# Spreading the query and key rows of a window attention: 12 DMA transfers a strip in place of 24

## What was changed

The tile of parts is split in two. For q it holds upper and lower; for each group of 32 channels one transfer writes the upper part to rows 0 and 2 of each four (its source is broadcast over a dimension of 2, 64 KB written), and one writes the lower part to row 1; row 3 keeps its zero. For k the parts tile holds the four rows side by side (upper twice, lower, zero); ScalarE writes the upper part twice in one instruction, GpSimd zeroes the fourth part once, and one transfer for each group turns the 4 KB of each channel into four rows of 1 KB. The key transfers start after the lower part; the transfers that GpSimd issued for the first strip are gone.

```diff
--- before.py
+++ after.py
@@ -564,7 +564,8 @@
         wqk_upper = sbuf("wqk_upper", [128, 256], F16)
         wqk_lower = sbuf("wqk_lower", [128, 256], F16)
         qf, kf = sbuf("q1", [128, 512]), sbuf("k1", [128, 512])
-        parts = sbuf("qk_parts", [128, 2, 4, 512], F16)
+        q_parts = sbuf("q_parts", [128, 2, 2, 512], F16)
+        k_parts = sbuf("k_parts", [128, 2, 4, 512], F16)
         ncs = sbuf("const_scores", [128, 2, 4, 8])
         tmax = sbuf("tile_max", [128, 2, 8])
         nmax = sbuf("nmax1", [128, 4, 2, 8])
@@ -593,7 +594,7 @@
         q_upper, q_lower, k_upper, k_lower = sem("q_upper"), sem("q_lower"), sem("k_upper"), sem("k_lower")
         q_spread = [sem(f"q_spread_{n}") for n in range(2)]
         k_spread = [sem(f"k_spread_{n}") for n in range(2)]
-        k_first_spread = sem("k_first_spread")
+        fourth_zeroed = sem("fourth_row_zeroed")
         v_made, v_ready = sem("v_made1"), sem("v_ready1")
         cs_made, cs_ready = sem("const_scores_made"), sem("const_scores_ready")
         scores_made, tmax_ready, nmax_ready = sem("scores_made1"), sem("tile_max_ready"), sem("nmax_ready1")
@@ -624,9 +625,9 @@
         def exists(s, ahead):
             return not isinstance(s, int) or 0 <= s + ahead < STRIPS
 
-        def keys_spread(t, par):
-
-            return dmas_done(t, par, 2, 12) - (4 * 16 if par == 0 else 0)
+        def twice(part):
+
+            return part.unsqueeze(1).broadcast_to([32, 2, 512])
 
         def following(s, par, u):
 
@@ -640,18 +641,22 @@
 
                 wait(sp, scores_made, (t - 1) * TILES)
                 sp.sem_inc(sp_waited, 1)
-                for rows, order, upper, lower, done in (
-                        (qs, ((0, 0), (2, 0), (1, 1)), q_upper, q_lower, q_spread),
-                        (ks, ((0, 2), (1, 2), (2, 3)), k_upper, k_lower, k_spread)):
-                    wait(sp, upper, t + 1)
-                    for part_row, part in order:
-                        if part % 2 == 1:
-                            wait(sp, lower, t + 1)
-                        if part == 3 and isinstance(t, int) and t == 0:
-                            continue
-                        for tile in range(4):
-                            sp.dma_start(rows[part_row:128:4, par, tile, :], parts[32 * tile:32 * tile + 32, par, part, :]
-                                         ).then_inc(done[par], 16)
+                wait(sp, q_upper, t + 1)
+                sp.sem_inc(sp_waited, 1)
+                for tile in range(4):
+                    sp.dma_start(qs[0:128:2, par, tile, :], twice(q_parts[32 * tile:32 * tile + 32, par, 0, :])
+                                 ).then_inc(q_spread[par], 16)
+                wait(sp, q_lower, t + 1)
+                sp.sem_inc(sp_waited, 1)
+                for tile in range(4):
+                    sp.dma_start(qs[1:128:4, par, tile, :], q_parts[32 * tile:32 * tile + 32, par, 1, :]
+                                 ).then_inc(q_spread[par], 16)
+                wait(sp, k_lower, t + 1)
+                sp.sem_inc(sp_waited, 1)
+                for tile in range(4):
+                    sp.dma_start(ks[:, par, tile, :],
+                                 k_parts[32 * tile:32 * tile + 32, par, :, :].rearrange("p x n -> p (x n)")
+                                 ).then_inc(k_spread[par], 16)
 
             each_strip(sp, spread)
 
@@ -684,16 +689,12 @@
                                    ALU.subtract).then_inc(xc_lower_ready, 1)
                 wait(pool, q_upper, t + 1)
                 wait(pool, xc_lower_ready, t + 1)
-                pool.tensor_tensor(parts[:, par, 1, :], qf[:, :], parts[:, par, 0, :], ALU.subtract).then_inc(q_lower, 1)
+                pool.tensor_tensor(q_parts[:, par, 1, :], qf[:, :], q_parts[:, par, 0, :], ALU.subtract).then_inc(q_lower, 1)
                 wait(pool, k_upper, t + 1)
                 wait(pool, q_lower, t + 1)
-                pool.tensor_tensor(parts[:, par, 3, :], kf[:, :], parts[:, par, 2, :], ALU.subtract).then_inc(k_lower, 1)
-                if isinstance(t, int) and t == 0:
-                    pool.wait_ge(k_lower, 1)
-                    for tile in range(4):
-                        pool.dma_start(ks[2:128:4, par, tile, :], parts[32 * tile:32 * tile + 32, par, 3, :]
-                                       ).then_inc(k_first_spread, 16)
-
+                pool.tensor_tensor(k_parts[:, par, 2, :], kf[:, :], k_parts[:, par, 0, :], ALU.subtract).then_inc(k_lower, 1)
+
+            pool.memset(k_parts[:, :, 3, :], 0.0).then_inc(fourth_zeroed, 1)
             each_strip(pool, body)
 
         @block.tensor
@@ -784,10 +785,8 @@
                 unit = t * UNITS + u
                 beta, gp = u // 2, u % 2
                 if u == 0:
-                    wait(pe, q_spread[par], dmas_done(t, par, 2, 12))
-                    wait(pe, k_spread[par], keys_spread(t, par))
-                    if isinstance(t, int) and t == 0:
-                        pe.wait_ge(k_first_spread, 4 * 16)
+                    wait(pe, q_spread[par], dmas_done(t, par, 2, 8))
+                    wait(pe, k_spread[par], dmas_done(t, par, 2, 4))
                 wait(pe, below_ready, unit - 1)
                 if beta == 0:
                     for h2 in range(2):
@@ -1018,8 +1017,8 @@
 
             def query_upper(t, par):
                 wait(act, q_ready, t + 1)
-                wait(act, q_spread[par], dmas_done(t - 2, par, 2, 12))
-                act.activation(parts[:, par, 0, :], qf[:, :], ACT.Copy).then_inc(q_upper, 1)
+                wait(act, q_spread[par], dmas_done(t - 2, par, 2, 8))
+                act.activation(q_parts[:, par, 0, :], qf[:, :], ACT.Copy).then_inc(q_upper, 1)
 
             def keys(t):
                 wait(act, k_made, t + 1)
@@ -1028,10 +1027,9 @@
 
             def key_upper(t, par):
                 wait(act, k_ready, t + 1)
-                wait(act, k_spread[par], keys_spread(t - 2, par))
-                if isinstance(t, int) and t == 2:
-                    act.wait_ge(k_first_spread, 4 * 16)
-                act.activation(parts[:, par, 2, :], kf[:, :], ACT.Copy).then_inc(k_upper, 1)
+                wait(act, k_spread[par], dmas_done(t - 2, par, 2, 4))
+                act.activation(k_parts[:, par, 0:2, :], kf[:, :].unsqueeze(1).broadcast_to([128, 2, 512]), ACT.Copy
+                               ).then_inc(k_upper, 1)
 
             def values(t, par):
                 wait(act, v_made, t + 1)
```

## The computation

```python
x = gamma * softmax(q @ k.T) @ v + x                  # first attention, along rows
xw = windows(layernorm(x))                            # 256 windows of 64 tokens
q, k, v = heads(xw @ qkv_w.T + qkv_b)                 # 8 heads of 8 channels
out = softmax(q @ k.T * HD**-0.5 + bias) @ v          # second attention
xf = rfft(xw); xf = concat(xf.real, xf.imag)          # the same weights on the spectrum
outf = softmax(qf @ kf.T * HD**-0.5) @ vf
x = x + (out + irfft(outf)) @ proj_w.T + proj_b
x = x + gelu(layernorm(x) @ fc1_w.T + fc1_b) @ fc2_w.T + fc2_b
```

## The kernel as it stood

| what | value |
|---|---|
| time, median of 3 | 816.99 us (816.97 to 824.43) |
| profiled execution | 824.82 us, span 823.2 us |
| TensorE matmul busy | 733.3 us, 89% of the span |
| VectorE, ScalarE, GpSimd busy | 578.2, 472.3, 289.3 us |
| mean granted TensorE clock | 0.928 |
| transfers into q_rows, k_rows | 384 + 384, of 32 KB, median 1.9 us from issue to landing |
| loads of x_in | 32, of 128 KB, median 2.3 us to landing |
| ScalarE copy of 128x512 to float16 | 0.62 us |

### Profiler output for the unedited kernel

How to read it: one execution, slowest core, us unless ns; L and a number is a source line. 1 busy time by engine, 2 the same in 40 slices (tenths; PEclk the granted TensorE clock), 3 DMA queues, 4 the chain that set the end, 5 groups by cost and what they waited for, 6 DMA issues and landing times. The chain is left out here.

```text
span 823.2 us, 36151 instructions
## 1 busy us (share of the span) xinstructions
PE 733.3 (89%) x13142; PEld 566.5 (69%) x13142; DVE 578.2 (70%) x1480; ACT 472.3 (57%) x1003; POOL 289.3 (35%) x366
## 2 busy tenths in 40 slices
PE   8899994578889999999999999999999997869996
PEld 6566662347768787787878878778778886735453
DVE  2487877337667787787877878778777787766663
ACT  3355552346455575656665656657655664348885
POOL 6345563433242332332333232333243231015553
PEclk9799996559899999999999999999999999959999
DMA  3345553011111111111111111111111111002222
GB/s 91 74 107 114 115 118 73 26 42 47 46 47 40 51 43 51 42 46 51 47 46 51 43 51 42 46 51 46 51 46 43 51 42 49 3 0 50 50 49 58
DMA packets 97873, 44.02 MB, mean 53 GB/s; under 512 B 72296, under 2 KB 96744, under 8 KB 97832
## 3 DMA queue, kind: packets, MB, share of 16 engines
q1 hardware_dynamic: 94632, 40.15, 19.9%
q0 software_dynamic: 3200, 3.33, 1.8%
HBM read 9.81 MB, written 8.42 MB: 22 GB/s over the span
## 5 line engine op out<-in xcount | busy, mean ns | idle before, releaser
L1057 ACT ACTIVATE probs_t<-bank 128x512 f32<-128x512 f32 x256 | 139.5, 594 | 41.6 <-PE bank L817 41.0
L902 DVE TENSOR_TENSOR below_max<-bank,nmax 128x1024 f32<-128x1024 f32 x128 | 156.7, 1224 | 8.4
L833 PEld LDWEIGHTS bank<-v,probs_t 128*64 128x64 f32 x4096 | 130.4, 138 | 27.1 <-ACT probs_t L1057 12.8
L817 PE MATMUL bank<-consts_a_sb,below_max 128*128 128x128 f32 x1024 | 143.2, 285 | 5.6 <-DVE below_max L902 5.6
L833 PE MATMUL bank<-v,probs_t 128*64 128x18 f32 x4096 | 143.0, 213 | 1.9 <-ACT probs_t L1057 1.9
L886 DVE TENSOR_REDUCE nmax<-bank 128x16 f32<-128x1024 f32 x64 | 78.0, 1219 | 94.0 <-PE bank L804 93.9
L817 PEld LDWEIGHTS bank<-consts_a_sb,below_max 128*128 128x128 f32 x1024 | 120.8, 147 | 14.8 <-issue 5.7
L687 POOL TENSOR_TENSOR qk_parts<-q,qk_parts 128x512 f16<-128x512 f32 x32 | 36.9, 1154 | 173.5 <-ACT qk_parts L1022 173.5
L683 POOL TENSOR_TENSOR tokens_lower<-tokens_c,tokens_upper 128x512 f16<-128x512 f32 x32 | 37.1, 1158 | 156.0 <-ACT tokens_upper L1010 155.9
L890 DVE TENSOR_REDUCE tile_max<-bank 128x16 f32<-128x1024 f32 x64 | 77.9, 1217 | 11.0 <-PE bank L804 10.8
L804 PEld LDWEIGHTS bank<-k_rows,q_rows 32*64 32x64 f16 x4096 | 43.7, 109 | 30.7 <-issue 28.8
(11 more groups left out here) (136 smaller groups left out, 1399.3 us busy)
## 6 DMA issues: line engine op xcount, KB each, us to landing
q_rows<-qk_parts SPq DMA_DIRECT2D x384, 32.0 KB, 1.9
k_rows<-qk_parts SPq DMA_DIRECT2D x380, 32.0 KB, 1.9
x_in<-x_rows SPq DMA_DIRECT2D x32, 128.0 KB, 2.3
x_rows<-x SPq DMA_DIRECT2D x32, 128.0 KB, 2.4
out<-y SPq DMA_DIRECT2D x96, 32.0 KB
xw<-x_rows POOLq DMA_DIRECT2D x64, 32.0 KB, 2.3
xw<-x_rows SPq DMA_DIRECT2D x64, 32.0 KB
out<-y POOLq DMA_DIRECT2D x32, 32.0 KB, 2.0
```

Of the source, the lines that this page charges most:

```text
L817: last = pe.transpose(ps_pt[h2][:, n * 128:(n + 1) * 128], below[:, u % 2, h2, n * 128:(n + 1) * 128], K["ident"])
L833: last = pe.matmul(ps_o[64 * a:64 * a + 64, head * NV:(head + 1) * NV], probs_t[:, u % 2, h2, tile * 128 + a * N:tile * 128 + (a + 1) * N] ...
L902: dve.tensor_tensor(below[:, u % 2, :, :].rearrange("p h (n j) -> p (h n) j", j=N), ps_pair(u), nmax[:, u, :, :].rearrange("p h n -> p (h ...
L1057: act.activation(probs_t[:, u % 2, h2, :], ps_pt[h2], ACT.Exp).then_inc(probs_ready, 1)
```

## Measured

Change in run time: -5.1%.

The changed kernel takes 778.80 us (median of 4, 776.01 to 780.18), where the kernel before took 818.51 us (median of 4, one more execution beside those of the table above). The ratio is 0.949 with a 95% interval of 0.9459 to 0.952: about 40 us less. The profiled execution has a span of 774.4 us.

What follows compares the result with a forecast made beforehand. The prediction took the second attention to be bound by serial transfer issues and the clock losses after its stalls. Gains of 32 us in steady strips and perhaps 2 in early ones, counted as 25 from 816.99, gave 792 us, 783 to 806.

Steps and rivals of the forecast that it cites:

- chain over two strips: Second attention: queries of one strip, spread by 24 SyncE transfers, scores; two strips take 32.8 us, TensorE's work about 15.6 each.
- Issue time by size: SyncE's queue, second attention: issue time does not grow with size, so 12 issues cost 5 to 8 us instead of 15.
- issue time by rows written: Rival for SyncE's spreading transfers: 17.6 us of issues, 2.5 us more per two strips, 853 us; slower had chance 0.04.
- about 5 had been said: Second attention's last spread rows: they land some 5 us before they are wanted, even with the keys held.
- The clock: Second attention, 200 to 690 us: granted clock averaged 0.97, losses mostly following stalls; if they stayed, only 13 us returns.
- the discount: Whole kernel: unprofiled time 6 us under the profiled span, so some clock losses probably not recoverable; 25 us counted.
- 32 us for the stretch from 200 to 690 us: Second attention: 28.7 strips at 15.96 us take 458 us instead of 490, 32 less.
- 2 for the strips ahead of it: One or two early strips of the second attention might give 2 us more.
- The steady strip: Second attention after the change: TensorE's own work sets the strip, at 15.96 us.

## Looking back

### Why the prediction had the cause but not the size

The prediction was 792 us, 783 to 806, and the kernel took 778.80 us: the gain was 40 us where 25 were forecast.

**The cause.** Each strip's query and key rows were spread by 24 transfers that SyncE issued one after another, 0.63 us each, 15.1 us a strip. The prediction said that this serial issue time closes a chain over two strips (queries, issues, landing, scores) that is longer than TensorE's own work, and that fewer issues bring the chain under it. That is the main cause of the result. With only 4 of the 24 issues taken away (the upper part of q written to its two rows by one transfer) strips 5 to 30 (25 of the 32) took 393.90 us, the same as with the whole change (393.91) and 26.1 less than before (419.99). With the whole change and 6 transfers a strip that nothing reads added to the queue they took 393.90 us too. With 12 added, so 24 again, TensorE waited 2.05 us on average for k_rows in every second strip and the kernel took 1.040 of the time before. In these strips it is a threshold, not a price for each transfer: the gain is whole once the rows land before TensorE comes to them, and nothing follows from landing earlier.

**Issue time by size: right.** The prediction put 12 issues at 5 to 8 us, since a 128 KB load of another stage issued in 0.40 us. They take 7.67 us, near the upper end; each costs 0.61 to 0.63 us at 32, 64 or 128 KB. The rival that it priced at 853 us, issue time by rows written, is thereby refuted. The rows land 5.4 us before their use; about 5 had been said. ScalarE's double copy for the keys (1.04 us instead of 0.62) disappears in that slack: the kernel with the q transfers alone merged does without it, and its strips 5 to 30 are no shorter.

**The clock: mechanism right.** The prediction took the clock losses to follow the stalls. With TensorE's idle time filled by matmuls whose results are overwritten, and all 24 transfers in place, the granted clock of strips 5 to 30 went from 0.98 to 1.00 and they took 10.7 us less; the whole kernel took 0.9845 of the time before. Removing the wait itself gives the other 15.4 us. In the kernel before, eight 128x128 matmuls that began 0.9 us after a stall of 1.21 us took 2.08 us, against 1.16 us elsewhere: 1.8 times as long, where the two levels of the clock, 1.2 and 2.4 GHz, lie a factor of two apart. The Trainium skill, page "TensorE: Matmul & The Clock Gate", section "Part 1: The HAM clock gate", says that the throttled state is the default and that activity releases it. The traces agree in so far as more activity, the matmuls in the stall, kept the clock at 1.00.

**The step that failed: the discount.** From the rows the prediction had added up 32 us for the stretch from 200 to 690 us and 2 for the strips ahead of it. It then cut these 34 to 25, because the median time before (816.99) lay 6 us under the span of the traced execution (823.2), with the argument that some clock losses would not be there to be recovered. This was wrong. The medians fell by 39.7 us, more than the 34 before the cut. The clock losses are in the other executions too: the kernel with the wait filled took about 14 us less in the median of four, at a mean clock of 0.945 to 0.953 where seven executions of the kernel before had 0.925 to 0.937. And the difference was scatter: the traced execution took 824.82 us, and those seven took 817.72 to 827.09. Part of its excess lies in a stage that the change doesn't touch: the second attention's first transform started at 147.8 us in it, and at 142.7 to 145.3 us in the traces of the five other kernels (the first 50 us ran at a clock of 0.90 before and 0.97 in the changed kernel). A difference of span and median says nothing about which stage holds it.

**Terms that were too small.** The steady strip was taken as 15.96 us, from one strip of the kernel before. But its neighbour, 16.84 us with a wait of 1.21, needs only 15.63 without the wait, and in the changed kernel strips of 15.96 and 15.57 us alternate. The work that the kernel before did from 200 to 690 us takes 452.36 us there, where 458 were forecast: 37.6 us less, not 32. (The row gives the ends of that stretch in the changed kernel, its length and TensorE's busy time and matmuls.)

```profile
192.89:645.25 452.36, 446.43 (x9527) 370.70 (x9523) 375.80 (x606) 308.32 (x603) 154.29 (x170) 1.00 0.25 58
```

The first five strips, from 173 to 263 us before, gained 12.2 us (89.7 to 77.5), nearly all of it from 200 us on, so in the 32 us of the sum and not in the 2. There SyncE's issues are slower, 8.3 to 8.8 us for 12 where they later take 7.5, the stalls are longer (up to 3.9 us) and the clock was at 0.88. These are two groups of 12 in the kernel before (start us, us, engine, line, operation, tiles, count):

```profile
207.09 8.46 SPq L653 DMA_DIRECT2D q_rows<-qk_parts  x12
215.59 8.60 SPq L653 DMA_DIRECT2D k_rows<-qk_parts  x12
```

Why issuing is slower there isn't shown; it is so in the changed kernel as well, in a few transfers. Ahead of 200 us the traces show 2.0 us besides the first attention, as forecast, though 1.4 of them came before the first scores, probably because GpSimd no longer issues 4 transfers (2.21 us) ahead of the second strip's centring, which the prediction did not name. Behind 690 us, where the prediction put nothing, another 4.1 us were gained. Together the traces show 43.7 us behind the first attention: the forecast 25, the 9 of the discount, 5.6 of the steady strip and 4.1 of the last strips. The medians show 39.7; where the other executions gained less can't be seen.

### What to carry to other kernels

Count the transfers that one queue issues in each turn of a loop, and set issue time plus landing against the turn: here the number of transfers cost, not their size, as size delayed landing by only 0.8 us from 32 to 128 KB. Merging only helps until the data lands before its use, so find that slack first; here a third of the change gave the whole gain of the steady strips, and more of it helped only outside them (the first five strips took 83.7 us with a third, 77.5 with all). Where a stall is removed from a TensorE-bound loop, add to the wait what the clock loses after it, two thirds as much again here (10.4 us on 15.6), and read both from windows of many strips, not from one. Before taking something off a sum because one execution was slower than the median, look in which stage it was slower.

### What the runs showed of the hardware

In the steady strips a DMA issue on SyncE's queue took 0.61 to 0.63 us for 32, 64 and 128 KB alike inside SBUF, and landing came 1.9, 2.1 and 2.7 us after issue (medians). It isn't one constant: the 128 KB loads of x_in issued in 0.40 us on the same queue, and in the first strips 12 issues took up to 8.8 us, 0.74 each. GpSimd's four 32 KB transfers in the kernel before landed 1.8 us after issue. The Trainium skill, page "DMA: Bandwidth & Descriptors", section "Anatomy of one DMA — SWDGE (gpsimd) path", gives a fixed part of about 2.0 us for transfers that GpSimd issues; the 1.8 us measured are a little under it.

The loss of clock grows faster than the stall. Over strips 5 to 30 of the kernel before, 12 waits of 1.2 us went with 10.4 us of longer matmuls; with the whole change and 12 added transfers a strip, 13 waits of 2.05 us (26.7 us in all) went with 30.6 us.

```profile
PE bank L794 <- DMA k_rows<-qk_parts: 14.3, 12, 1.2
```

The loss comes in lumps. Of the 12 waits of 1.2 us six were followed by a strip of 17.5 to 17.6 us, the other six by one of 16.0 us. The strip from 414.20 to 430.16 us stands right behind such a wait and ran at a granted clock of 1.00; the one behind the next wait took 17.60 us at 0.90 (the third number from the end):

```profile
447.00:464.60 17.60, 17.21 (x332) 14.58 (x332) 13.12 (x21) 9.57 (x19) 4.51 (x6) 0.90 0.17 45
```

After the 13 longer waits no strip escaped: the one behind each took 17.1 to 18.5 us, where the same strips took 15.6 us in the changed kernel. So a queue that is a little later can cost more than its lateness: with 24 issues and waits that were 0.85 us longer, the kernel was 4% slower than the kernel before.
